# Layer one's TensorE work put together at the head of each chunk, and its result spread ahead of other loads

## The edit

TensorE's phase issues both pairs of layer one and the leftover pass first, and then the minus part of pair 0 and the eight pairs of layer two; before, the minus part and the first pair of layer two stood between layer one's two pairs. VectorE makes the second product of layer one ahead of layer two's second. ScalarE splits the leftover ahead of the minus part, and makes `x1` ahead of the first high part. SyncE issues the first two DMAs of `x1_arr` ahead of all four `rot` tiles rather than after two of them; the other four stay where they were. The amount of work is the same. The first chunk of TensorE is reordered in the same way.

```diff
-X1_BEFORE = 2
+X1_BEFORE = (0, 2)
...
-            def spread_x1(i, k):
-
-                sp.wait_ge(x1_ready, 2 * i + k + 1)
-                if exists(i, k, 2):
-                    sp.wait_ge(z2_ready, PAIRS2 * (2 * i + k - 1))
+            def spread_x1(i, k, order):
+
                 s = k % 2
-                for u in range(2):
-                    sp.dma_start(x1_arr[:, s, u, :], repeated(u, 0, 32)).then_inc(x1_arr_here[s][0], 16)
-                for r in range(2):
+                if order == 0:
+                    if exists(i, k, 2):
+                        sp.wait_ge(z2_ready, PAIRS2 * (2 * i + k - 1))
+                    sp.wait_ge(x1_ready, 2 * i + k + 1)
                     for u in range(2):
-                        sp.dma_start(x1_arr[64 * r:64 * r + 64, s, 2 + u, :],
-                                     repeated(u, 16 * (1 - r), 16)).then_inc(x1_arr_here[s][1], 16)
+                        sp.dma_start(x1_arr[:, s, u, :], repeated(u, 0, 32)).then_inc(x1_arr_here[s][0], 16)
+                else:
+                    for r in range(2):
+                        for u in range(2):
+                            sp.dma_start(x1_arr[64 * r:64 * r + 64, s, 2 + u, :],
+                                         repeated(u, 16 * (1 - r), 16)).then_inc(x1_arr_here[s][1], 16)
...
-                    if t == X1_BEFORE:
-                        spread_x1(i, k + 1)
+                    if t in X1_BEFORE:
+                        spread_x1(i, k + 1, X1_BEFORE.index(t))
                     sp.wait_ge(z2_ready, PAIRS2 * (2 * i + k) + TILE_READ[t])
                     load_rot(i, k + 2, t)
...
                 products1(i, k + 1, 0)
+                products1(i, k + 1, 1)
                 products2(i, k, 1)
-                products1(i, k + 1, 1)
...
             def phase(i, k):
+                high16(i, k + 1)
                 minus(i, k, 0)
-                high16(i, k + 1)
                 if exists(i, k, 1):
                     sum2(i, k - 1)
+                relu1(i, k + 1)
                 high(i, k, 0)
-                relu1(i, k + 1)
                 sum1_begin(i, k + 1)
...
             def phase(i, k):
                 pair1(i, k + 1, 0)
-                pair2_minus(i, k, 0)
-                pair2(i, k, PE_ORDER[0])
                 pair1(i, k + 1, 1)
                 apart16(i, k + 1)
-                for p in PE_ORDER[1:]:
+                pair2_minus(i, k, 0)
+                for p in PE_ORDER:
                     pair2(i, k, p)
```

More of the change, by code:

```diff
@@ L253, in phase @@
                 for t in range(4):
-                    if t == X1_BEFORE:
-                        spread_x1(i, k + 1)
+                    if t in X1_BEFORE:
+                        spread_x1(i, k + 1, X1_BEFORE.index(t))
                     sp.wait_ge(z2_ready, PAIRS2 * (2 * i + k) + TILE_READ[t])
                     load_rot(i, k + 2, t)
-            spread_x1(0, 0)
+            for order in range(2):
+                spread_x1(0, 0, order)
             phase(0, 0)
@@ L265, in _ @@
                 phase(i, 1)
-            spread_x1(LOOPS, 1)
+            for order in range(2):
+                spread_x1(LOOPS, 1, order)
             sp.wait_ge(z2_ready, PAIRS2 * (CH - 1))
@@ L699, in _ @@
             keep_awake(2)
-            pair2_minus(0, 0, 0)
-            pair2(0, 0, PE_ORDER[0])
             pair1(0, 1, 1)
             apart16(0, 1)
-            for p in PE_ORDER[1:]:
+            pair2_minus(0, 0, 0)
+            for p in PE_ORDER:
                 pair2(0, 0, p)
```

## The program it belongs to

```python
def _cin_layer(h, h0, W, b):
    Wr = W.reshape(W.shape[0], Hn, Mn)
    x = jnp.einsum('bhd,bmd,ohm->bod', h, h0, Wr) + b[None, :, None]
    return relu(x)
...
x1 = _cin_layer(h0, h0, W1, b1)          # h0: 32 fields
direct2 = _cin_layer(x1[:, :64], h0, W2, b2)
z = jnp.sum(jnp.concatenate([x1[:, 64:], direct2], axis=1), axis=-1)
h = concatenate([z, dense_ctx], axis=1)
h = maximum(h @ W_top1 + b_top1, 0.0)
h = maximum(h @ W_top2 + b_top2, 0.0)
y = h @ W_top3
```

## Baseline

| | us |
|---|---|
| time, median of 3 runs (lowest, highest) | 2172.09 (2171.31, 2173.1) |
| time of the profiled execution | 2178.57 |
| its span in the trace | 2176.9 |
| TensorE matmul busy | 2119.0 (97%) |
| VectorE busy | 1934.5 (89%) |
| ScalarE busy | 1350.3 (62%) |
| GpSimd busy | 842.0 (39%) |
| DMA queues of hardware and software, share of 16 engines | 56.8% and 22.7% |
| VectorE's layer-two products, idle before them, waiting for the `x_arr` DMA | 71.9 |
| one leftover pass (2 matmuls) in the chain of waits | 0.47 |
| one VectorE product, and one low part | 2.29 |
| one VectorE leftover product | 1.22 |

### One profiled run, no edit

The page is one execution under the profiler, slowest core; times in us unless marked ns, Lnnn a source line. Parts: engine busy times, 40 slices in busy tenths (PEclk is TensorE's granted clock), DMA queues, the critical chain, the costliest instruction groups (busy, mean ns, idle before and its releaser), DMA issues.

```text
span 2176.9 us, 24873 instructions
## 1 busy us (share of the span) xinstructions
PE 2119.0 (97%) x6364; PEld 1199.8 (55%) x6364; DVE 1934.5 (89%) x912; ACT 1350.3 (62%) x4751; POOL 842.0 (39%) x707
## 2 busy tenths in 40 slices
PE   3999999999999999999999999999999999999998
PEld 1455555555555555555555555555555555555554
DVE  2899999999998999989999999999999999988991
ACT  1466666666666666666666666666666766666653
POOL 4334434434534434434434434434434434433100
PEclk8899999999999999999999999999999999999999
DMA  6788888878878778878889788878778888878860
GB/s 199 170 203 217 203 196 209 209 190 224 202 187 208 195 192 221 200 193 207 204 196 218 196 199 213 206 194 220 205 194 216 203 200 209 207 188 204 200 146 0
DMA packets 124158, 426.90 MB, mean 196 GB/s; under 512 B 25601, under 2 KB 25985, under 8 KB 115826
## 3 DMA queue, kind: packets, MB, share of 16 engines
q1 hardware_dynamic: 92562, 322.24, 56.8%
q0 software_dynamic: 31584, 104.51, 22.7%
HBM read 195.97 MB, written 12.60 MB: 96 GB/s over the span
## 4 chain that ended last, share of the span: by engine, by line
PE 84%; DMA 6%; DVE 3%; SPq 3%; issue 2%; ACT 1%; POOL 1%; DVEq 0%; ACTq 0%; POOLq 0%
PE ps L642 61%; PE ps L623 20%; DMA x_arr<-x 4%; SPq L223 2%; PE ps L633 1%; DVE z L411 1%; DMA z_parts<-leftover 1%; DVE z_low L419 1%; POOL gathered L292 1%; DVE leftover L396 1%; ACT x L514 1%; DMA rot<-field_rows 1%; PE ps L732 1%; SPq L220 0%; PE ps L726 0%
## 5 line engine op out<-in xcount | busy, mean ns | idle before, releaser
L457 DVE TENSOR_TENSOR z<-x_arr,rot 128x2048 f32<-128x2048 f32 x512 | 1153.7, 2285 | 81.2 <-DMA x_arr<-x 71.9
L642 PE MATMUL ps<-z,w_sb 128*128 128x512 f32 x2048 | 920.1, 592 | 0.0
L642 PEld LDWEIGHTS ps<-z,w_sb 128*128 128x128 f32 x2048 | 387.7, 189 | 391.6 <-issue 368.2
L521 ACT ACTIVATE ps<-ps,b_sb 128x64 f32<-128x64 f32 x2048 | 588.2, 303 | 13.8 <-PE ps L642 7.0
L292 POOL DMA_INDIRECT gathered<-in_table,row_no x256 | 522.5, 2041 | 73.0 <-issue 68.5
L559 ACT ACTIVATE z_high<-z 128x2048 fp32r<-128x2048 f32 x192 | 370.2, 1928 | 252.8 <-DVE z L457 247.8
L419 DVE TENSOR_TENSOR z_low<-z,z_high 128x2048 fp32r<-128x2048 f32 x192 | 439.1, 2287 | 87.6 <-ACT z_high L559 87.6
L623 PE MATMUL ps<-z,w_sb 128*128 128x512 f32 x1024 | 465.0, 597 | 23.4 <-DVE z L411 23.2
L521 ACT ACTIVATION_READ_ACCUMULATOR ps<-ps,b_sb 128x1 f32 x2048 | 468.9, 229 | 0.0
L306 POOL DMA_DIRECT2D gates<-ids_sb x128 | 66.5, 519 | 983.6 <-ACT z_parts L505 649.2
L623 PEld LDWEIGHTS ps<-z,w_sb 128*128 128x128 f32 x1024 | 193.9, 191 | 251.9 <-issue 215.7
(11 more groups left out here) (45 smaller groups left out, 955.4 us busy)
## 6 DMA issues: line engine op xcount, KB each, us to landing
rot<-field_rows SPq DMA_DIRECT2D x256, 512.0 KB, 7.1
x_arr<-x SPq DMA_DIRECT2D x128, 512.0 KB, 7.6
x_arr<-x SPq DMA_DIRECT2D x256, 256.0 KB, 6.1
zs<-z POOLq DMA_DIRECT2D x64, 1024.0 KB, 10.8
fields<-field_rows SPq DMA_DIRECT2D x63, 512.0 KB, 4.1
leftover<-field_rows SPq DMA_DIRECT2D x64, 256.0 KB
z_parts<-leftover POOLq DMA_DIRECT2D x64, 256.0 KB, 3.6
field_rows<-gathered POOLq DMA_DIRECT2D x62, 128.0 KB, 4.7
```

What stands on the lines that cost most here:

```text
L457: dve.tensor_tensor(z[:, SLOT2[p], :, :], x1_arr[:, k, 2 * ARR[p]:2 * ARR[p] + 2, :], rot[:, k, TILE[p]:TILE[p] + 1, :].to_broadcast([P, 2 ...
L521: last = act.activation(ps[rows, half, at:at + D], ps[rows, half, at:at + D], ACT.Relu, bias=bias[rows, :], accum_out=sums[rows, e:e + 1])
L642: last = pe.matmul(ps2[k % 2][:, half, :], w[:, a, :], tile[:, a, half * HALF:(half + 1) * HALF], start=(begin and a == 0 and m == 0), sto ...
```

## Forecast, written ahead of the run

TensorE was taken to bound the kernel: 62 chunks at 32.28 us and a last of 24.95 make 2026.3 of 2041.99 us, leaving about 15.7 of waits. Winning 9 gave 2163 us, range 2156 to 2172.

## Timing with the edit

Run time went up by 15.0%.

| | before | after |
|---|---|---|
| time, median (lowest, highest), us | 2172.60 (2171.31, 2173.19), 4 runs | 2499.51 (2492.38, 2504.57), 4 runs |
| ratio to before, 95% interval | | 1.1503 [1.1474, 1.1533] |
| span of the profiled execution, us | 2176.9 | 2496.5 |
| TensorE matmul busy, us | 2119.0 | 2225.1 |
| VectorE busy, us | 1934.5 | 1932.4 |

The change costs 15%, about 5 us a chunk. The span grew by 319.6 us: TensorE's idle time by 213.5 us (from 57.9 to 271.4), and its busy time, for the same matmuls, by 106.1 us.

The account below looks back on a forecast made before the run.

Parts of the forecast that it names:

- TensorE bounds the kernel at 32.28 us a chunk: Whole kernel: a chunk in which TensorE waits for nothing takes 32.28 us, and the change takes no matmul away.
- some 9 to 15.7 us of waits: TensorE over all chunks: about 15.7 us are waits, perhaps only 9 in the timed median; 9 expected won.
- x1 comes earlier: Layer one's end: 16 matmuls of 5.30 us move behind it, so x1 and its spread come 5.3 us earlier.
- The leftover pass is needed 6.9 us into the chunk: TensorE's leftover pass: needed at 6.9 us instead of 12.2; the 3.6 us z_parts DMA leaves about 2 us over.
- `zs` frees pair 0's buffer at about 22 us into the chunk: Minus part ends 3.9 us later; zs (10.8 us) beside the spread frees the buffer at 22 us, 24 would do.
- the strongest way to a slower end: Spread and zs, side by side, take 3 us longer; chunks 0.8 us late, about 2209 us; slower at chance 0.12.
- 8.1 us of VectorE's work between landing and next chunk: VectorE after x1's spread lands: a product, a low part, the leftover product and layer one's first, 8.1 us.

## Looking back

### Why the prediction was wrong

The prediction was 2163 us, a gain of 9; the kernel took 2499.5 us, 15% more.

The main cause: the change moved the 8 matmuls of pair 0's minus part behind the leftover pass, and with them the start of a 1 MB adding DMA (`zs`) into the same 2 us as the spread of `x1`. With these 8 matmuls put back between layer one's pairs, and all else left as changed, the kernel took 2181.9 us (ratio 1.0017) and the DMA 7.1 us; in the changed kernel the DMA took 17.6 us. With only TensorE's and VectorE's new orders on the old kernel the loss was there (2467.1 us), and with the changed kernel's `zs` DMA cut to 16 of 2048 columns, which leaves out nearly all of what it adds, it was gone (2162.7 us).

Point by point:

- TensorE bounds the kernel at 32.28 us a chunk, and some 9 to 15.7 us of waits are all that can be won. Nothing speaks against this: with `zs` cut to 16 columns the chain of waits was 96% TensorE and the time 2162.7 us, 14.2 below the 2176.8 that the kernel before took beside it. But that kernel moves 1 MB less in each chunk, so it does not show that the reordering alone can win as much.
- x1 comes earlier, so VectorE no longer waits for its spread. The wait did go (71.9 us before, 17.2 in the changed kernel and 18.9 with the minus part put back, which is the one at the start). But it did not become time: with the minus part put back VectorE waited 90.0 us for `rot` tiles instead of 5.3, and the kernel was no faster. The `rot` wait comes with SyncE's new order, in which two `rot` tiles stand behind the first part of the spread: with this order alone on the kernel before, it was 81.8 us. The prediction had counted the gain on one stream and no loss on the other. Whether the `rot` wait is what ate the gain was not tried.
- The leftover pass is needed 6.9 us into the chunk, and its DMA leaves 2 us over. This held: its DMA took 3.6 us as before, and TensorE waited 4.5 us for it in the whole run (3.8 before).
- `zs` frees pair 0's buffer at about 22 us into the chunk, where 24 would do. This is the step that failed. It took the DMA's duration, 10.8 us, from a kernel in which it started ahead of the spread, for one in which it starts beside it. In one chunk of the changed kernel's trace it landed at 27.6 us, against 18.5 in one of before: 3.8 us of the difference come from the later issue (10.6 us into the chunk for 6.7), and 5.2 from the stretch (17.0 us for 11.8). The spread had been issued 1.8 us ahead of it, and in 3 of its first 4.3 us GpSimd's queue moved 0.02 MB. The prediction named this collision as the strongest way to a slower end, but gave it 3 us of stretch and 2209 us in all, at a chance of 0.12.
- What a late landing costs was also counted too low. By the prediction's own count, 8.1 us of VectorE's work between landing and next chunk, a landing at 27.6 gives a chunk of 35.7 us; this one took 36.6. The late landing held up VectorE's product, then pair 7's low part, then TensorE's last pair (192.5 us of waits), and after such a pause the matmuls ran at a granted clock of 0.50, which is 1.2 GHz: the three groups of split products, pair 7's among them, were busy 96.6 us longer (327.5, 273.2 and 271.0 us for 292.2, 241.9 and 241.0), which is most of the 106.1 us.

How the 5 us a chunk add up: the busy share of the DMA engines times the span, over 64 chunks, is 0.795 x 2176.9 / 64 = 27.0 us a chunk before, and 0.751 x 2496.5 / 64 = 29.3 us after, for the same bytes; the time in which they stood idle went from 7.0 to 9.7 us. With only TensorE's and VectorE's new orders it was 0.728 x 2470.9 / 64 = 28.1 us busy and 10.5 idle. More than half of the loss, in both, is time in which the DMA engines were idle as well, presumably because what lets the next transfers start came late. This is a count and not a cause. But with the minus part put back all the same bytes went through at no loss, so it was not their sheer number.

That a second buffer for pair 0 made it worse (2622.6 us, with `rot` waited for 530.2 us in place of `zs` 349.1) and that two `rot` tiles put ahead of the whole spread helped little (2487.1 us, with `zs` waited for 420.2 us and `rot` 2.7) say the same: there are two waits, one for `zs` and one for `rot`. Each run took away one of them, and the other grew.

The Trainium skill states in "DMA: Bandwidth & Descriptors", section "Issuing engines are not separate DMA queues", that DMAs started by different engines run on the same 16 DMA engines and interleave. The traces agree: `zs` is issued by GpSimd and the spread by SyncE, and `zs` took 17.6 us beside the spread, 7.1 with 4 us of lead.

What stays open: no run took away both waits, the one for `zs` and the one for `rot`, so it is not shown whether the transfers could start side by side at no loss in some other order of queues and buffers. The split of the loss between the later start and the stretch is worked out from one chunk, not tried.

### What to carry to other kernels

A DMA's time to landing in a profile belongs to its neighbours as much as to its size: before moving what starts it, list what else will be in flight at the new place, and price it with the bytes of all of them. Here, with DMA engines busy for 27 of 34 us, the 8 matmuls that let `zs` start had to stay ahead of the work that starts the spread, although they take 1.9 us themselves. When one named wait is removed and another of the same size appears, neither is the whole cause: look for what both have in common.

### What the runs showed of the hardware that was not expected

- The same 1 MB adding DMA within SBUF landed after a median of 7.1 us with 4 us of lead, of 10.8 us in the kernel before, where it starts beside two `rot` tiles, and of 17.6 us, at most 21.2, when it was issued 1.8 us behind the spread.
- Of two large DMAs started within 2 us, the one issued later mostly paid. `zs` behind the spread took 17.6 us. With only TensorE's and VectorE's new orders, `zs` was issued 0.4 us ahead of the spread in the chunk read; its median there was 11.1 us, and the spread's first two DMAs took 11.2 us where they took 7.6 before.
- A queue that is behind holds the issuing engine too: SyncE needed 2.88 us to issue two `rot` DMAs in the kernel before, where they stand ahead of the spread, and 8.32 us in the changed kernel, where they stand right behind its first part. Most of that is not the collision's doing: with only SyncE's order changed on the kernel before, at no loss of time, it needed 6.89 us.
- The busy share of the DMA engines says little of the work done. In the changed kernel's collision it was 0.86 at 79 GB/s; behind the start of a spread with hardly a byte of `zs` beside it, 0.97 at 113 GB/s; in the kernel before, 1.05 at 283 GB/s.
- TensorE's clock fell to 0.50 of full in the 3 us behind a stretch in which it was busy 0.88 us of 3. The Trainium skill, "TensorE: Matmul & The Clock Gate", section "What's actually happening", gives 1.2 and 2.4 GHz as the two states, and the trace agrees: its granted clock is 0.50 there and 1.00 before.
